# Cross attention: weights normalised after the mix instead of before it, scores in two row halves

### What does this kernel compute?

```python
def xattn(q, k, v, Wc, bc):   # q (8, 256, 512); k = v = ctx_512 (8, 256, 128)
    qh = q.reshape(b, s, 4, 4, 32).transpose(0, 2, 3, 1, 4)      # 4 groups x 4 heads of 32
    kh = k.reshape(b, s, 4, 32).transpose(0, 2, 1, 3)
    vh = v.reshape(b, s, 4, 32).transpose(0, 2, 1, 3)
    scores = einsum('bghsd,bgtd->bghst', qh, kh) / sqrt(32)
    probs = softmax(scores, axis=-1)
    out = einsum('bghst,bgtd->bghsd', probs, vh)
    return out.transpose(0, 3, 1, 2, 4).reshape(b, s, 512) @ Wc.T + bc

x = x + delta_rule(layernorm(x))
x = x + xattn(layernorm(x), ctx_512, ctx_512, Wc, bc)
x = x + ffn(layernorm(x))
```

### Which lines change?

The queries are scaled by 1/sqrt(32) when they are copied out of PSUM, so the negated maxima serve as the bias of the exponential and the separate shift is gone. The probabilities are transposed and mixed as the exponential leaves them; the second bank's copy moves from VectorE to ScalarE. The sums of all 16 heads are kept, inverted once for each batch and half, and TensorE multiplies them (each broadcast to 32 columns) with the identity, which gives one factor for each channel and token in PSUM. ScalarE copies these to SBUF, and VectorE multiplies the mixed values in PSUM by them before they are split into two parts. The scores of heads 0 and 1 now use rows 0 to 63 alone and those of heads 2 and 3 rows 64 to 127.

```diff
-        shift = [sb(f"shift{u}", [P, PER], F32) for u in U]
-        sums = [sb(f"sums{u}", [P, PER], F32) for u in U]
-        r_sums = [sb(f"r_sums{u}", [P, PER], F32) for u in U]
+        sums = [sb(f"sums{u}", [P, HEADS], F32) for u in U]
+        r_sums = [sb(f"r_sums{u}", [P, HEADS], F32) for u in U]
+        r_both = sb("r_chan", [P, 2, D], F32)
+        r_chan = [r_both[:, u, :] for u in U]
...
+                    if c == 0:
+                        pe.wait_ge(spread_done[u], b)
                     for i in range(2):
-                        last = pe.matmul(ps_s[u][i][:, :], q_t[u][:, c, :], k_blocks[:, c, 2 * i:2 * i + 2, :],
+                        pair = slice(2 * HD * i, 2 * HD * i + 2 * HD)
+                        last = pe.matmul(ps_s[u][i][:, :], q_t[u][pair, c, :], k_blocks[pair, c, 2 * i:2 * i + 2, :],
                                          start=True, stop=True)
                     last.then_inc(s_ps[u], 1)
...
-                    pe.wait_ge(norm_done[u], GROUPS * b + c + 1)
+                    pe.wait_ge(exp_done[u], GROUPS * b + c + 1)
...
+                def spread(b, u):
+
+                    pe.wait_ge(rs_done[u], b + 1)
+                    pe.wait_ge(pt0_done[u], GROUPS * (b + 1))
+                    for c in range(GROUPS):
+                        for j in range(PER):
+                            head = r_sums[u][:, PER * c + j:PER * c + j + 1].to_broadcast([P, HD])
+                            last = pe.matmul(ps_s[u][0][HD * j:HD * j + HD, P * c:P * c + P], head, ident[:, :],
+                                             start=True, stop=True)
+                    last.then_inc(spread_ps[u], 1)
...
+                            if before and (c, u) == (0, 0):
+                                spread(b - 1, 1)
+                            if (c, u) == (GROUPS - 1, 1):
+                                spread(b, 0)
                             if before or c + u:
                                 mix(*last_tile(b, c, u))
...
-                                   ACT.Copy).then_inc(q_done[u], 1)
+                                   ACT.Copy, scale=SCALE).then_inc(q_done[u], 1)
...
-                    act.wait_ge(shift_done[u], GROUPS * b + c + 1)
+                    act.wait_ge(max_done[u], GROUPS * b + c + 1)
                     act.wait_ge(pt_ps[u], GROUPS * b + c)
+                    if c == 0:
+                        act.wait_ge(rs_done[u], b)
                     for j in range(PER):
                         last = act.activation(probs[u][:, j, :], ps_s[u][j // 2][:, T * (j % 2):T * (j % 2) + T], ACT.Exp,
-                                              bias=shift[u][:, j:j + 1], scale=SCALE, accum_out=sums[u][:, j:j + 1])
+                                              bias=neg_max[u][:, j:j + 1],
+                                              accum_out=sums[u][:, PER * c + j:PER * c + j + 1])
                     last.then_inc(exp_done[u], 1)
-
-                def normalise(b, c, u):
-                    act.wait_ge(rs_done[u], GROUPS * b + c + 1)
-                    for j in range(PER):
-                        last = act.activation(probs[u][:, j, :], probs[u][:, j, :], ACT.Copy, scale=r_sums[u][:, j:j + 1])
-                    last.then_inc(norm_done[u], 1)
 
                 def turned(b, c, u):
                     act.wait_ge(pt_ps[u], GROUPS * b + c + 1)
                     act.wait_ge(pv_ps[u], GROUPS * b + c)
-                    act.activation(probs_t[u][:, 0, :, :].rearrange("p j s -> p (j s)"), ps_s[u][0][:, :],
-                                   ACT.Copy).then_inc(pt0_done[u], 1)
+                    for k, done in enumerate((pt0_done, pt1_done)):
+                        act.activation(probs_t[u][:, k, :, :].rearrange("p j s -> p (j s)"), ps_s[u][k][:, :],
+                                       ACT.Copy).then_inc(done[u], 1)
+
+                def spread(b, u):
+
+                    act.wait_ge(spread_ps[u], b + 1)
+                    act.wait_ge(weighted_done[u], b)
+                    act.activation(r_chan[u], ps_s[u][0][:, :], ACT.Copy).then_inc(spread_done[u], 1)
 
                 def mixed(b, u):
-                    act.wait_ge(pv_ps[u], GROUPS * (b + 1))
+                    act.wait_ge(weighted_done[u], b + 1)
                     act.wait_ge(c_ps[u], b)
                     act.activation(mix_hi[u][:, :, :], ps_v[u][:, :, :], ACT.Copy).then_inc(mhi_done[u], 1)
...
                                 queries(b + 1, 0)
+                            if (c, u) == (GROUPS - 1, 1):
+                                spread(b, 0)
+                            if before and (c, u) == (0, 0):
+                                spread(b - 1, 1)
                             weigh(b, c, u)
                             if before and (c, u) == (0, 0):
                                 queries(b, 1)
-                            normalise(b, c, u)
...
                 def maxima(b, c, u):
                     dve.wait_ge(s_ps[u], GROUPS * b + c + 1)
+                    dve.wait_ge(exp_done[u], GROUPS * b + c)
                     for i in range(2):
                         last = dve.tensor_reduce(neg_max[u][:, 2 * i:2 * i + 2],
                                                  ps_s[u][i][:, :].rearrange("p (j t) -> p j t", j=2), AX_X, ALU.max, negate=True)
                     last.then_inc(max_done[u], 1)
-                    dve.wait_ge(max_done[u], GROUPS * b + c + 1)
-                    dve.wait_ge(exp_done[u], GROUPS * b + c)
-                    dve.tensor_scalar(shift[u][:, :], neg_max[u][:, :], SCALE, None, ALU.mult).then_inc(shift_done[u], 1)
-
-                def reciprocals(b, c, u):
-                    dve.wait_ge(exp_done[u], GROUPS * b + c + 1)
-                    dve.wait_ge(norm_done[u], GROUPS * b + c)
+
+                def reciprocals(b, u):
+                    dve.wait_ge(exp_done[u], GROUPS * (b + 1))
+                    dve.wait_ge(spread_ps[u], b)
                     dve.reciprocal(r_sums[u][:, :], sums[u][:, :]).then_inc(rs_done[u], 1)
 
-                def turned(b, c, u):
-                    dve.wait_ge(pt_ps[u], GROUPS * b + c + 1)
-                    dve.wait_ge(pv_ps[u], GROUPS * b + c)
-                    dve.tensor_copy(probs_t[u][:, 1, :, :].rearrange("p j s -> p (j s)"),
-                                    ps_s[u][1][:, :]).then_inc(pt1_done[u], 1)
+                def weighted(b, u):
+
+                    dve.wait_ge(pv_ps[u], GROUPS * (b + 1))
+                    dve.wait_ge(spread_done[u], b + 1)
+                    mixed_heads = ps_v[u][:, :, :].rearrange("p k t -> p (k t)")
+                    dve.tensor_tensor(mixed_heads, mixed_heads, r_chan[u], ALU.mult).then_inc(weighted_done[u], 1)
...
-                                turned(*last_tile(b, c, u))
+                            if before and (c, u) == (0, 0):
+                                reciprocals(b - 1, 1)
+                            if (c, u) == (GROUPS - 1, 1):
+                                reciprocals(b, 0)
+                            if before and c == 0:
+                                weighted(b - 1, u)
```

More of the change, by code:

```diff
@@ L1301, in attend @@
         wo_raw = ([probs[u][:, :, :].rearrange("p (o j) t -> p o (j t)", o=2) for u in U]
-                  + [sb("wo_raw", [P, 2, D], F32)[:, :, :], k_rep[:, :, :, :, :].rearrange("p k c j d -> p k (c j d)")])
+                  + [r_both[:, :, :], k_rep[:, :, :, :, :].rearrange("p k c j d -> p k (c j d)")])
         WP = KO // 2
@@ L1320, in attend @@
                                                                  two("rstd1_done"), two("xn1_done"))
[L1321 to L1324, removed]
+        t_ps, q_done, s_ps, max_done, exp_done = two("t1_ps"), two("q_done"), two("s_ps"), two("max_done"), two("exp_done")
+        rs_done, spread_ps, spread_done, weighted_done = (two("rs_done"), two("spread_ps"), two("spread_done"),
+                                                          two("weighted_done"))
+        pt_ps, pt0_done, pt1_done, pv_ps = two("pt_ps"), two("pt0_done"), two("pt1_done"), two("pv_ps")
         mhi_done, mlo_done, c_ps, x2_done, x2_dma = (two("mhi_done"), two("mlo_done"), two("c_ps"), two("x2_done"),
@@ L1618, in _ @@
                 turn_probs(B - 1, GROUPS - 1, 1)
+                spread(B - 1, 1)
                 mix(B - 1, GROUPS - 1, 1)
@@ L1896, in step @@
                             maxima(b, c, u)
-                            if before or c + u:
-                                turned(*last_tile(b, c, u))
+                            if before and (c, u) == (0, 0):
[4 more added lines that the diff above has]
+                                weighted(b - 1, u)
                             if before and (c, u) in ((0, 1), (1, 0)):
@@ L1906, in step @@
                                 split(b + 2, 0, c - 2)
-                            reciprocals(b, c, u)
                             if after and (c, u) in ((1, 1), (3, 0)):
@@ L1954, in _ @@
                 step(B - 1, True, False, False)
```

(3 more changed lines are left out.)

### What does the profiler show before the change?

One profiled execution on the slowest core, in us unless ns is written; L12 is line 12 of the kernel. 1 busy time (PEld: TensorE's weight loads), 2 busy tenths in 40 slices (PEclk: granted clock), 3 DMA queues, 4 the chain that ended last, 5 costly groups with the idle time before them and its releaser, 6 DMA issues. The chain is left out here.

```text
span 2338.8 us, 56010 instructions
## 1 busy us (share of the span) xinstructions
PE 2090.1 (89%) x19136; PEld 1512.8 (65%) x19160; DVE 1779.7 (76%) x4181; ACT 1602.4 (69%) x4506; POOL 703.2 (30%) x610
## 2 busy tenths in 40 slices
PE   5699899899899899999999899668998999747998
PEld 2477677777777777777777777556666666424544
DVE  7677777778778778778778778447888888755997
ACT  3588788788788788778778778446776677633443
POOL 7212112112111121121121121104666666641332
PEclk8799999999999999999999999679999999977999
DMA  3100100000000000000000000062333332113111
GB/s 75 50 10 22 33 9 27 28 9 27 28 9 27 28 9 27 28 18 23 23 18 23 23 18 23 19 192 78 98 100 103 94 96 79 55 56 98 57 56 52
DMA packets 122930, 108.16 MB, mean 46 GB/s; under 512 B 12080, under 2 KB 97072, under 8 KB 122800
## 3 DMA queue, kind: packets, MB, share of 16 engines
q1 hardware_dynamic: 122800, 106.87, 14.7%
HBM read 72.24 MB, written 34.60 MB: 46 GB/s over the span
## 5 line engine op out<-in xcount | busy, mean ns | idle before, releaser
L588 PE MATMUL proj<-xn_hi,w_lo 128*128 x768 | 366.8, 478 | 0.0
L589 PE MATMUL proj<-xn_lo,w_hi 128*128 x768 | 307.3, 400 | 0.0
L590 PE MATMUL proj<-xn_hi,w_hi 128*128 x768 | 306.1, 399 | 0.0
L973 DVE SCALAR_TENSOR_TENSOR qkv<-conv_in,taps,qkv 128x512 f32<-128x512 f32 x384 | 279.6, 748 | 0.0
L1194 POOL TENSOR_TENSOR o_scale<-o_var,neg_half 128x4 f32<-128x4 f32 x68 | 67.6, 1010 | 572.4 <-DVE o_var L994 572.3
L1210 POOL TENSOR_TENSOR k_len<-sumsq,pos_half 128x4 f32<-128x4 f32 x32 | 47.1, 1472 | 599.1 <-DVE sumsq L1141 599.1
L1085 DVE TENSOR_TENSOR i_less_r<-bank_c,join_mask 128x256 f16<-128x256 f32 x330 | 124.4, 417 | 102.7 <-PE bank_c L652 102.1
L892 ACT ACTIVATE inv<-bank_b 128x256 f16<-128x256 f32 x330 | 112.2, 382 | 118.8 <-PE bank_b L673 114.9
L590 PEld LDWEIGHTS proj<-xn_hi,w_hi 128*128 128x128 f32 x768 | 146.3, 191 | 35.1
L588 PEld LDWEIGHTS proj<-xn_hi,w_lo 128*128 128x128 f32 x768 | 145.9, 190 | 24.3
L839 ACT ACTIVATE g_mask<-mask_ge,g_cols 128x128 fp32r<-128x128 f32 x528 | 158.0, 408 | 0.0
(11 more groups left out here) (287 smaller groups left out, 5909.9 us busy)
## 6 DMA issues: line engine op xcount, KB each, us to landing
out_t<-o_out SPq DMA_DIRECT2D x68, 256.0 KB, 2.0
o_raw<-out_t SPq DMA_DIRECT2D x32, 512.0 KB, 5.5
w_raw<-in_L_attn_W_qkv_dram SPq DMA_DIRECT2D x36, 256.0 KB, 2.8
wq_dram<-wq_q SPq DMA_DIRECT2D x48, 128.0 KB, 2.0
w_raw<-in_L_attn_W_z_dram SPq DMA_DIRECT2D x18, 256.0 KB, 2.7
x_sb<-in_x_dram SPq DMA_DIRECT2D x16, 256.0 KB, 2.7
x_in<-in_x_dram SPq DMA_DIRECT2D x16, 256.0 KB, 5.7
wq_raw<-in_L_ffn_w_gate_dram SPq DMA_DIRECT2D x16, 256.0 KB, 2.7
```

What stands on the lines that cost most here:

```text
L588: pe.matmul(out, w_lo[:, k, cols], sh.xn_hi[:, k, tok], start=(k == 0), stop=False)
L589: pe.matmul(out, w_hi[:, k, cols], sh.xn_lo[:, k, tok], start=False, stop=False)
L590: product = pe.matmul(out, w_hi[:, k, cols], sh.xn_hi[:, k, tok], start=False, stop=(k == KT - 1))
L973: dve.scalar_tensor_tensor(out=out, in0=conv_in[:, j, :, k:k + T], scalar=taps[:, j, k:k + 1], in1=out, op0=ALU.mult, op1=ALU.add).then_in ...
```

### How fast was the old version?

| | before |
|---|---|
| time, median of 3 runs | 2345.78 us (2344.98 to 2346.96) |
| the profiled execution's own time | 2340.47 us |
| its span in the trace | 2338.8 us |
| granted TensorE clock, mean | 0.95 |
| TensorE matmul busy over the span | 2090.1 us (89%) |
| VectorE busy over the span | 1779.7 us (76%) |
| ScalarE busy over the span | 1602.4 us (69%) |
| GpSimd busy over the span | 703.2 us (30%) |

### What did the forecast say?

The prediction took TensorE as the attention stage's nearest limit, its own work first and then its waits. Its terms, -40 + 20 - 18 + 8 = -30, with relief about -36, gave 2310 us, 8 times in 10 between 2284 and 2338.

### Faster or slower?

New time over old: 0.9756, so faster.

| | before | after |
|---|---|---|
| time, median | 2346.37 us (2344.98 to 2349.11, 4 runs) | 2289.2 us (2287.81 to 2291.95, 4 runs) |
| ratio, 95% interval | | 0.9756 [0.974, 0.9773] |
| span of the profiled execution | 2338.8 us | 2290.2 us |
| TensorE / VectorE / ScalarE busy over the span | 2090.1 / 1779.7 / 1602.4 us | 2065.7 / 1732.6 / 1530.1 us |

The account below looks back on a forecast made before the run.

Parts of the forecast that it names:

- TensorE is the nearest limit, so its own work counts first: Attention stage: TensorE is busy 44.92 of 50 us, VectorE 42.99, ScalarE 35.40; TensorE's work counts first, then its waits.
- Scores: the two row halves overlap, 29 to 58 us, likeliest 40: Attention scores: products on separate row halves and banks run side by side, saving 0.45 to 0.9 us a tile, 64 tiles.
- The spread adds 20 us on TensorE: Attention normalisation: 32 added records for each batch, twice 0.64 us, 16 times, cost TensorE about 20 us.
- Half of TensorE's 35 us of waits goes, 18 us: Before transposes and mix TensorE idles 35.0 us; a tile's chain nearly 2 us shorter removes half, about 18 us.
- the relief on ScalarE and VectorE: Attention stage: less work on ScalarE and VectorE may give some more, taking the sum from -30 to about -36 us.
- ScalarE's stands for the spread cost 8 us: Twice a batch ScalarE stands before an exponential until the spread is done; 0 to 1 us each, 8 us of 16.
- VectorE loses a copy: Attention stage: VectorE loses a copy of 0.68 us a tile and the shift, part of the shorter chain.
- The sum: Attention stage: -40 + 20 - 18 + 8 = -30 us, with relief about -36, so 2310 us.

### Why was the prediction right in direction and range, and too small in its sum?

Forecast were 2310 us with a range of 2284 to 2338; measured were 2289.2 us (before 2346.37), 57 us less where 36 were forecast. The main cause of the measured outcome is that the change shortened two limits that stood nearly level, TensorE's work and each tile's chain through ScalarE and VectorE. Over five batches in the middle of the stage the score halves alone saved 2.3 us, the new way to normalise alone 3.0, and both together 25.1. With only the score halves put into the kernel before it took 2339.2 us (5 us less than its baseline of 2344.63), since TensorE's busy time over five batches fell by 21.9 us and its idle time rose by 19.5. With only the new normalising, the scores on all rows, it took 2318.47 us (26 us less). In the whole kernel the two together give 57 us, 26 more than their sum.

- *TensorE is the nearest limit, so its own work counts first.* Half right. It was the nearest by busy time (44.92 of 50 us), but the chain lay right behind, as the run with the halves alone shows. A busy share of 90% does not say how much of a gain the next limit lets through.
- *Scores: the two row halves overlap, 29 to 58 us, likeliest 40.* Right in mechanism, and nearly in size as TensorE's work. Four records take 1.13 instead of 1.98 us, which is nearly full overlap. Of these 0.85 us a tile, 0.3 come back around the scores, where products change between 128 and 64 rows. TensorE's busy time fell by 0.55 us a tile (290.36 to 268.51 us over 40 tiles), an estimate of 35 us for 64 tiles. With both products on the same 64 rows the records took 1.98 us again, and the kernel 2340.61 us. What failed is that the term was added as time of the kernel: with the halves alone only 5 us arrived. The Trainium skill, TensorE: Matmul & The Clock Gate, section "Why this matters for your kernels", says that a single product on 32 rows takes as long as one on 128 and that the gain is tile concurrency. This case agrees for 64 rows: a record of the scores took 640 ns with both products on the same 64 rows and 625 ns on all rows (1650 to 1950 us). In the finished kernel the halves are worth 29 us (2318.47 - 2289.2).
- *The spread adds 20 us on TensorE.* Mis-sized: 16 spreads of 0.90 us each are 14 us.
- *Half of TensorE's 35 us of waits goes, 18 us.* This is the step that failed. Halves and chain together were forecast at 40 + 18 + 6 = 64 us (the 6 for the relief on ScalarE and VectorE); the changed kernel without its spread ran 89 us faster than before (2344.63 to 2255.54). With the halves in and no spread, the shorter chain was worth 83.7 us (2339.2 to 2255.54). Two things were left out. The term counted the waits that the kernel before had, and not those that the overlap would have uncovered (idle time over five batches 25.9 us before, 45.4 with the halves alone). And its window ended at 2030 us, while the last batch begins at 2012 us: there no projection hides the chain, a tile took 5.73 us or more, and with the new chain and all rows 4.39. With the scores on all rows the last stretch up to the feed-forward stage's first products shrank from 96.1 to 82.7 us, while five batches in the middle of the stage shrank by 3.0 us. Nor did the term hold the clock: in that last stretch the granted clock rose from 0.79 to 0.90, and 6.2 of the 13.4 us were TensorE's busy time.
- *ScalarE's stands for the spread cost 8 us.* Too little. All that the spread brings with it cost 33.7 us (2289.2 - 2255.54), where 28 were forecast (20 + 8). With the queries' copy moved ahead of the stand the kernel took 2271.19 us, so 18 us of it came from queries handed out late: TensorE waited 2.59 us a batch, and in four of five batches the work behind the wait ran at the lower clock level. The prediction priced the waiting engine and not the one that waits for it, nor the clock.
- *VectorE loses a copy.* Rightly named, without a price of its own. With that copy back on VectorE the kernel took 2301.14 us, 12 us more. The Trainium skill, TensorEngine Tiling (Array Packing), section "PSUM Bottleneck", advises to use both ScalarE and VectorE to empty PSUM; here two copies on ScalarE (596 ns each) beat one on each, so the measurement decides otherwise. In the run with one copy on each, VectorE's queue was by far the fuller one (258.25 us busy of 295.21, ScalarE 160.53); that this is the reason is likely, but no run shows it by itself.
- *The sum.* Two errors had opposite signs: halves and chain gave 25 us more than forecast (89 against 64), and the spread cost 6 us more (33.7 against 28). The range held the result by some luck: with the spread at its forecast price the time would have been about 2283.5 us, just outside 2284 to 2338.

### What carries over to other kernels?

Where two limits are nearly level, price each part of a change with the other parts in place: the two parts here were worth 5 and 26 us alone and 57 together. Read the rows of the batches that lack the filling work separately, since a shorter chain pays there first (13.4 us in the last stretch against 3.0 us in five full batches). When a new wait is put into an in-order engine, look at what that engine does next for the others: moving one copy ahead of such a wait was worth 18 us.

### What did the runs show of the hardware that was not expected?

- Matmuls on rows 0 to 63 and on rows 64 to 127, into different PSUM banks, overlap almost fully even as pairs of f32 records: 1.13 us for four against 1.98 us on the same rows.
- Products on 64 rows between products on 128 rows had a price of their own. With both score products on the same 64 rows the kernel was 22 us slower than on all 128 (2340.61 against 2318.47 us); from the product in front of the scores to the one behind the transposes it was 3.09 us against 2.74, and the transposes' weights were no longer loaded ahead. So the overlap saved 0.85 us a tile by the records, and 0.55 us by TensorE's busy time.
- In four of five steady batches of the changed kernel the wait of 2.59 us was followed by work at the lower clock level, 1.2 in place of 2.4 GHz (granted clock 0.50 from 1753.82 to 1755.90 us): scores of 2.08 us in place of 1.13, transposes of 1.20 to 1.97 in place of 1.09. In the other batch the scores behind the same wait took 1.13 us. Over the five batches the same instructions took TensorE 269.22 us without the wait instead of 275.79, 6.6 us less, at a granted clock of 1.00 instead of 0.97.
